# Gated cross-attention block: fp8 output in quarters, row scaling shared with ScalarE, output projection in two banks, one reciprocal moved ahead of a copy

## The edit

- The row scaling `ya` is done half on VectorE and half on ScalarE, with a factor `rsy` that GpSimd computes.
- Three of the four mean matmuls of `wq1` stand ahead of the transposes of `yu`, the fourth behind the product; the transposed residual `yd` moves behind the product, and one filler matmul is gone.
- The product `Z` is in three parts (128, 128 and 256 columns) in three banks. ScalarE takes the size of part 0 while VectorE scales part 1, then they swap; ScalarE does both for part 2.
- ScalarE copies the means `wmean` behind `xht`.
- The output projection goes to two banks of 256 columns, and each half of `x3` waits for its own.
- The last block's transposes use banks `SC[2]` and `SC[3]`.
- `sums(5)` stands ahead of `probt_copy(BANKS + 3)` in VectorE's queue.

```diff
-        WO, LG, LOWT, ELT = SC[0], PT[0], SC[1], SC[2]
+        LAST = [[SC[2], SC[1]], [SC[2], SC[3]]]
+        WO, LG, LOWT, ELT = [SC[0], SC[1]], PT[0], SC[1], SC[2]
...
-        Y, YQT, Z, XHT, XLT, UP = [SC[1], SC[0]], [PT[0], PT[1]], [A, SC[2]], [SC[1], SC[0]], [A, O], [A, PT[1]]
+        Y, YQT, Z, XHT, XLT, UP = [SC[1], SC[0]], [PT[0], PT[1]], [A, O, SC[2]], [SC[1], SC[0]], [A, O], [A, PT[1]]
+        ZCOLS = [slice(0, P), slice(P, HALF), slice(HALF, DM)]
...
             if n % BANKS == BANKS - 1:
-                return SC[(n - 1 - h // (BH // 2)) % S_BANKS][:, at]
+                return LAST[n // BANKS][h // (BH // 2)][:, at]
...
-                    pe.wait_ge(S["probs"], 2 * BANKS - S_BANKS + 1)
-                last = mm(WO[:, :], o1[:, rep, :], wo1[:, rep, :], start=rep == 0, stop=rep == REP - 1)
-                if rep == REP - 1:
-                    last.then_inc(S["wo_mm"], 1)
+                    pe.wait_ge(S["probs"], 2 * BANKS - S_BANKS + 2)
+                for h in range(2):
+                    last = mm(WO[h][:, 0:HALF], o1[:, rep, :], wo1[:, rep, h * HALF:(h + 1) * HALF], start=rep == 0,
+                              stop=rep == REP - 1)
+                    if rep == REP - 1:
+                        last.then_inc(S["wo_mm"], 1)
...
             pe.wait_ge(S["zeroed"], 6)
-            wq1_mean_mm(0)
-
-            for c in range(NCH):
-                pe.wait_ge(S["yd"], c // 2 + 1)
-                mm(XHT[c // 2][:, c % 2 * P:(c % 2 + 1) * P], yd[:, c * P:(c + 1) * P], ident, start=c % 2 == 0, stop=False)
-            warm(1, A)
+            for c in range(NCH - 1):
+                wq1_mean_mm(c)
...
-            for h in range(2):
-                for c in range(NCH):
+
+            def z_mm(part, chunks):
+                at = ZCOLS[part]
+                for c in chunks:
                     pe.wait_ge(S["yqt"], c // 2 + 1)
-                    last = mm(Z[h][:, 0:HALF], yqt[:, c, :], wq8[:, c, h * HALF:(h + 1) * HALF], start=c == 0,
-                              stop=c == NCH - 1)
-                last.then_inc(S["z_mm"], 1)
-
-
-            for c in range(1, NCH):
-                wq1_mean_mm(c)
+                    last = mm(Z[part][:, 0:at.stop - at.start], yqt[:, c, :], wq8[:, c, at], start=c == 0, stop=c == NCH - 1)
+                    if c == NCH - 1:
+                        last.then_inc(S["z_mm"], 1)
+
+            z_mm(0, (0, 1))
+            z_mm(1, (0, 1))
+            z_mm(0, (2, 3))
+            z_mm(1, (2, 3))
+            z_mm(2, (0, 1, 2, 3))
+
+
+            for c in range(NCH):
+                pe.wait_ge(S["yd"], c // 2 + 1)
+                mm(XHT[c // 2][:, c % 2 * P:(c % 2 + 1) * P], yd[:, c * P:(c + 1) * P], ident, start=c % 2 == 0, stop=False)
+            wq1_mean_mm(NCH - 1)
...
                 act.wait_ge(S["yd"], h + 1)
+                if h == 1:
+                    act.wait_ge(S["rsy"], 1)
+                    act.activation(ya[:, at], yd[:, at], ACT.Copy, scale=rsy[:, 0:1]).then_inc(S["ya_late"], 1)
                 act.activation(ym[:, at], yd[:, at], ACT.Abs, scale=rs[:, 1:2]).then_inc(S["ym"], 1)
...
-            act.wait_ge(S["z_mm"], 1)
-            act.activation(za[:, 0:HALF], Z[0][:, 0:HALF], ACT.Abs, scale=fac[:, F_SIZE:F_SIZE + 1]).then_inc(S["za"], 1)
-            act.activation(zs[:, 0:HALF], Z[0][:, 0:HALF], ACT.Copy, scale=fac[:, F_OUT:F_OUT + 1]).then_inc(S["zs"], 1)
-            act.wait_ge(S["zs_late"], 1)
-            act.activation(za[:, HALF:], Z[1][:, 0:HALF], ACT.Abs, scale=fac[:, F_SIZE:F_SIZE + 1]).then_inc(S["za"], 1)
+            for part in range(3):
+                act.wait_ge(S["z_mm"], part + 1)
+                if part == 1:
+                    act.wait_ge(S["zs_dve"], 1)
+                at = ZCOLS[part]
+                act.activation(za[:, at], Z[part][:, 0:at.stop - at.start], ACT.Abs, scale=fac[:, F_SIZE:F_SIZE + 1])\
+                    .then_inc(S["za"], 1)
+            act.activation(zs[:, HALF:], Z[2][:, 0:HALF], ACT.Copy, scale=fac[:, F_OUT:F_OUT + 1]).then_inc(S["zs"], 1)
...
-            act.wait_ge(S["wq1_mean"], 1)
-            act.activation(wmean[:, :], WQ1_MEAN[:, :], ACT.Copy).then_inc(S["wmean"], 1)
             for h in range(2):
                 act.wait_ge(S["xht_mm"], h + 1)
                 act.activation(xht[:, 2 * h:2 * h + 2, :], XHT[h][:, 0:HALF].rearrange("p (c i) -> p c i", c=2),
                                ACT.Copy).then_inc(S["xht"], 1)
+            act.wait_ge(S["wq1_mean"], 1)
+            act.activation(wmean[:, :], WQ1_MEAN[:, :], ACT.Copy).then_inc(S["wmean"], 1)
...
-            dve.tensor_scalar(ya[:, :], yd[:, :], rs[:, 1:2], 1.0 / FP8_SHIFT, ALU.mult, ALU.mult).then_inc(S["ya"], 1)
+            dve.tensor_scalar(ya[:, 0:HALF], yd[:, 0:HALF], rs[:, 1:2], 1.0 / FP8_SHIFT, ALU.mult, ALU.mult)\
+                .then_inc(S["ya"], 1)
             dve.wait_ge(S["ya"], 1)
             for h, at in enumerate(halves):
+                if h == 1:
+                    dve.wait_ge(S["ya_late"], 1)
...
-            dve.wait_ge(S["z_mm"], 2)
-            dve.tensor_scalar(zs[:, HALF:], Z[1][:, 0:HALF], fac[:, F_OUT:F_OUT + 1], None, ALU.mult)\
-                .then_inc(S["zs_late"], 1)
-            dve.wait_ge(S["zs"], 1)
-            dve.wait_ge(S["zs_late"], 1)
+            for part in (1, 0):
+                if part == 1:
+                    dve.wait_ge(S["z_mm"], 2)
+                else:
+                    dve.wait_ge(S["za"], 1)
+                dve.tensor_scalar(zs[:, ZCOLS[part]], Z[part][:, 0:P], fac[:, F_OUT:F_OUT + 1], None, ALU.mult)\
+                    .then_inc(S["zs_dve"], 1)
+            dve.wait_ge(S["zs_dve"], 2)
             for h, at in enumerate(halves):
-                dve.wait_ge(S["za"], h + 1)
+                dve.wait_ge(S["za"], h + 2)
+                if h == 1:
+                    dve.wait_ge(S["zs"], 1)
...
             row_max(BANKS + 6)
+            sums(5)
             probt_copy(BANKS + 3)
-            sums(5)
             row_max(BANKS + 7)
...
-            dve.wait_ge(S["wo_mm"], 1)
             dve.wait_ge(S["x2m"], 1)
-            for at in halves:
-                dve.scalar_tensor_tensor(out=x3[:, at], in0=WO[:, at], scalar=gain[:, 1:2], in1=x2m[:, at], op0=ALU.mult,
-                                         op1=ALU.add).then_inc(S["x3"], 1)
+            for h, at in enumerate(halves):
+                dve.wait_ge(S["wo_mm"], h + 1)
+                dve.scalar_tensor_tensor(out=x3[:, at], in0=WO[h][:, 0:HALF], scalar=gain[:, 1:2], in1=x2m[:, at],
+                                         op0=ALU.mult, op1=ALU.add).then_inc(S["x3"], 1)
...
             root(1)
+            pool.wait_ge(S["rs"], 2)
+            pool.tensor_scalar(rsy[:, :], rs[:, 1:2], 1.0 / FP8_SHIFT, None, ALU.mult).then_inc(S["rsy"], 1)
```

More of the change, by code:

```diff
@@ L104, in flamingo_block @@
         prob = sb("prob", [P, P_BUFS, BH, P]); probt = sb("probt", [P, 2, BH * P])
-        yd = sb("yd", [P, DM]); ya = sb("ya", [P, DM]); ym = sb("ym", [P, DM]); yt = sb("yt", [P, DM])
+        yd = sb("yd", [P, DM]); ya = sb("ya", [P, DM]); rsy = sb("rsy", [P, 1]); ym = sb("ym", [P, DM]); yt = sb("yt", [P, DM])
         yu = sb("yu", [P, DM], BF16); yqt = sb("yqt", [P, NCH, P], BF16)
@@ L148, in flamingo_block @@
              oraw oraw_dve o0t_mm rec0 on0 on0t_mm
-             gelu wog g0 y_mm bnx yd ya ym yt yu yqt_mm yqt z_mm za zs zs_late zt zu zq x2m x2
+             gelu wog g0 y_mm bnx yd rsy ya ya_late ym yt yu yqt_mm yqt z_mm za zs zs_dve zt zu zq x2m x2
              xht_mm xht q1_mm q1 o1 wo_mm x3 xlt_mm xlt lg_mm low_mm lg nml el elt_mm rl gup lowt lst up_mm xo out"""
@@ L752, in last_probt_copy @@
                 dve.wait_ge(S["pv"], n - 1)
-                dve.tensor_copy(probt[:, n % 2, 0:middle], SC[(n - 1) % S_BANKS][:, 0:middle])
+                dve.tensor_copy(probt[:, n % 2, 0:middle], LAST[n // BANKS][0][:, 0:middle])
                 dve.wait_ge(S["probt_mm"], n + 1)
                 dve.wait_ge(S["probt"], n)
-                dve.tensor_copy(probt[:, n % 2, middle:], SC[(n - 2) % S_BANKS][:, middle:]).then_inc(S["probt"], 1)
+                dve.tensor_copy(probt[:, n % 2, middle:], LAST[n // BANKS][1][:, middle:]).then_inc(S["probt"], 1)
             def row_max(n):
```

## The computation

```python
x = x + tanh(g_xattn[0]) * L0_xattn(layernorm(x), ctx, mask, ...)   # 8 heads, 4 windows of 128, gelu, projection
x = x + tanh(g_ffn[0]) * L0_ffn(layernorm(x), w, ...)
x = x + tanh(g_xattn[1]) * L1_xattn(layernorm(x), ctx, ...)          # 32 query heads on 8 key heads of 16, projection wo
x = x + tanh(g_ffn[1]) * L1_ffn(layernorm(x), A, B, Wr, br)          # 8 low-rank experts, softmax routing

def L0_ffn(x, w, input_scale, weight_scale, output_scale):
    q = lambda v, s: clip(v / s, -448, 448).astype(float8_e4m3fn)
    out = einsum('bsk,nk->bsn', q(x, input_scale) * input_scale, q(w, weight_scale) * weight_scale)
    return q(out, output_scale) * output_scale
```

## Baseline

| | before |
|---|---|
| median of 3 runs | 69.78 us (69.54 to 69.83) |
| the profiled execution: its time | 69.71 us |
| its span, slowest core (core 6) | 67.7 us |
| spans of the 8 cores | 67.0 to 67.7 us |
| busy: TensorE | 58.3 us, 86% |
| busy: VectorE | 47.1 us, 70% |
| busy: ScalarE | 40.3 us, 60% |
| busy: GpSimd | 29.8 us, 44% |
| chain that ended last | TensorE 58%, VectorE 18%, ScalarE 12%, issue 5%, GpSimd 3% |

### Profiler output for the unedited kernel

How to read it: one execution, slowest core, us unless ns; L and a number is a source line. 1 busy time by engine, 2 the same in 40 slices (tenths; PEclk the granted TensorE clock), 3 DMA queues, 4 the chain that set the end, 5 groups by cost and what they waited for, 6 DMA issues and landing times.

```text
span 67.7 us, 1344 instructions; the slowest of 8 cores (67.0 to 67.7 us)
## 1 busy us (share of the span) xinstructions
PE 58.3 (86%) x443; PEld 36.4 (54%) x445; DVE 47.1 (70%) x123; ACT 40.3 (60%) x148; POOL 29.8 (44%) x48
## 2 busy tenths in 40 slices
PE   4999997699979798995999999579995998989830
PEld 1332665657536367972647979464654454349410
DVE  0084789959798995998499738958987954093550
ACT  0710309999996969979698014999999411031100
POOL 6411021798998999881000610376759500003000
PEclk9999999999999999999999999999999999999999
DMA  0798989998997000000000000000000000000004
GB/s 0 236 108 128 155 329 412 410 344 178 260 332 295 27 5 0 0 0 0 10 0 0 0 0 0 0 0 0 0 10 0 0 0 0 0 0 0 0 1 154
DMA packets 2183, 5.74 MB, mean 85 GB/s; under 512 B 383, under 2 KB 832, under 8 KB 1922
## 3 DMA queue, kind: packets, MB, share of 16 engines
q1 hardware_dynamic: 1886, 5.52, 28.8%
q10 hardware_dynamic: 292, 0.15, 0.8%
HBM read 5.41 MB, written 0.26 MB: 84 GB/s over the span
## 4 chain that ended last, share of the span: by engine, by line
PE 58%; DVE 18%; ACT 12%; issue 5%; POOL 3%; DVEq 1%; POOLq 0%
PE SC L195 8%; PE PT L250 7%; PE SC L217 6%; ACT prob L554 6%; PE SC L381 6%; PE SC L349 4%; DVE probt L771 4%; POOL prob L975 3%; DVE nmax L760 3%; ACT prob L552 3%; PE O L291 2%; PE A L195 2%; PE SC L231 2%; PE A L367 2%; PE A L291 2%
## 5 line engine op out<-in xcount | busy, mean ns | idle before, releaser
L554 ACT ACTIVATE prob<-SC,nmax 128x128 f32<-128x128 f32 x32 | 11.3, 445 | 2.3 <-DVE nmax L760 2.3
L760 DVE TENSOR_REDUCE nmax<-SC 128x4 f32<-128x512 f32 x16 | 10.6, 684 | 2.5 <-PE SC L217 1.3
L250 PE MATMUL PT<-w,prob 128*128 128x128 f32 x56 | 9.2, 286 | 2.4 <-POOL prob L975 1.9
L552 ACT ACTIVATE prob<-SC,nmax 128x128 f32<-128x128 f32 x32 | 9.2, 467 | 2.0 <-DVE nmax L760 2.0
L771 DVE COPY probt<-PT 128x512 f32<-128x512 f32 x14 | 9.5, 683 | 1.3 <-PE PT L250 1.2
L975 POOL TENSOR_TENSOR prob<-prob,prec 128x512 f32<-128x512 f32 x7 | 7.2, 1041 | 6.5 <-DVE prec L765 6.5
L970 POOL TENSOR_TENSOR rs<-ve,halfm 128x1 f32<-128x1 f32 x4 | 2.3, 585 | 16.8 <-DVE ve L699 16.6
L554 ACT ACTIVATION_READ_ACCUMULATOR prob<-SC,nmax 128x1 f32 x32 | 9.1, 285 | 0.0
L250 PEld LDWEIGHTS PT<-w,prob 128*128 128x128 f32 x56 | 5.9, 140 | 5.8 <-POOL prob L975 2.9
L195 PE MATMUL SC<-warm_src 128*128 128x512 bf16 x12 | 5.3, 632 | 0.9 <-POOL warm_src L1012 0.9
L217 PE MATMUL SC<-k,q 64*128 64x256 f32 x32 | 4.3, 399 | 0.5 <-ACT prob L552 0.5
(11 more groups left out here) (189 smaller groups left out, 126.2 us busy)
## 6 DMA issues: line engine op xcount, KB each, us to landing
wf<-in_wf SPq DMA_DIRECT2D x2, 512.0 KB, 8.5
wq<-in_wq SPq DMA_DIRECT2D x1, 1024.0 KB, 10.7
wo<-in_wo SPq DMA_DIRECT2D x1, 1024.0 KB, 13.6
wkv<-in_wkv SPq DMA_DIRECT2D x1, 512.0 KB, 10.0
wlow<-in_wlow SPq DMA_DIRECT2D x1, 272.0 KB, 13.6
x<-in_x SPq DMA_DIRECT2D x1, 256.0 KB, 2.8
ctxn<-in_ctxn SPq DMA_DIRECT2D x1, 256.0 KB, 8.4
ctxt<-in_ctxt SPq DMA_DIRECT2D x1, 256.0 KB, 10.6
```

Source lines behind the costliest of these rows:

```text
L250: last = pe.transpose(probt_bank(n, h), prob[:, n % P_BUFS, h, :], ident)
L552: last = act.activation(out, src, ACT.Exp, bias=nmax[:, n, h:h + 1])
L554: last = act.activation(out, src, ACT.Exp, bias=nmax[:, n, h:h + 1], accum_out=psum_[:, n - BANKS, h:h + 1])
L760: dve.tensor_reduce(nmax[:, n, :], SC[n % S_BANKS][:, :].rearrange("p (h j) -> p h j", h=BH), AX_X, ALU.max, negate=True).then_inc(S["nmax ...
```

## Timing with the edit

Run time stayed within half a per cent, down by 0.43%.

| | before | after |
|---|---|---|
| median time | 69.81 us | 69.50 us |
| ratio, 95% interval | | 0.9957 (0.9945 to 0.997) |
| longest span of the 8 cores, median | 67.8 us | 67.3 us |
| time less the longest span, median | 2.0 us | 2.2 us |
| span of the profiled core | 67.7 us | 67.3 us |

The change gains 0.43%, 0.30 us, where 1.0 us was forecast. The spans are 0.5 us shorter, and 0.2 us of that is lost outside them.

A forecast was written before the change was run, and what follows sets the result against it. Two stretches were taken to set the end: the fp8 product and block 13. With the output projection, 0.55 + 0.40 + 0.05 = 1.0 us off 69.78 us gave 68.8 us, range 68.2 to 69.5 us.

The forecast's parts named there:

- The step on block 13: Second attention: reciprocal ahead of the copy, GpSimd's multiplication starts near 50.27 us, not 50.77 us, TensorE moving along; 0.4 us.
- The step on the fp8 product: First attention: moved mean chunks and quarters read crosswise let the clip end and transposed sum start near 35.3 us; 0.55 us.
- The other half of that step: TensorE's queue at the fp8 product: two of three mean chunks, 0.86 us each, leave the place behind the product.
- The step on the row scaling: Ahead of the fp8 product: half a tile leaves VectorE, about 0.2 us less there, some 0.37 us more on ScalarE.
- the term of 0.55 us: The gain forecast at the fp8 product: the transposed sum starts 0.55 us earlier, near 35.3 us in place of 35.86 us.
- The step on the two banks: Output projection: residual sum starts 0.43 us earlier, but fillers hold TensorE until 60.02 us, so only 0.05 us counted.

## Afterwards

### Why the prediction was wrong in its size

**What caused the measured gain.** One line: in VectorE's queue, the reciprocal that block 13 of the attention needs now stands ahead of a copy for block 11. With that line alone moved, the kernel before went from 69.8 to 69.34 us (ratio 0.9925, 0.9904 to 0.9946), and its longest span from 67.8 to 67.35 us. The whole change has the same span, 67.3 us, but takes 69.5 us. All the rest of the change, without that line, left the span at 67.7 us. So the rest gains at most 0.1 us inside the spans. Outside them it costs 0.2 us with the line moved and 0.9 us without.

**The step on block 13 was right.** The prediction said that GpSimd's multiplication of block 13, which started at 50.77 us behind a reciprocal that waited for a copy of 0.69 us, would start near 50.27 us, and that TensorE would carry 0.4 us of that to the end. It started at 50.35 us, and the last residual sum came 0.47 us earlier, measured from a common mark in the first attention.

**The step on the fp8 product failed; 0.55 us was put at what was 0.09 us.** The product is read in parts of 128 columns, each by ScalarE for its sizes and by VectorE for its scaled values, crosswise: each engine takes one part while the other takes the other, then they swap. The prediction took such a reading for about 0.28 us and put the second rounding at 34.1 us and the end of the clip at 35.3 us. They came at 34.49 and 35.69 us. Two things went wrong in that term:
- The time that counts was mis-sized. Two readings of 128 columns on one engine do start 0.27 to 0.29 us apart, but the other engine has to wait for the end of one, and a reading took ScalarE 0.37 us and VectorE 0.35 us, where 256 columns had taken 0.47 and 0.48 us.
- Crosswise reading is a series. ScalarE's size of part 1 has to wait until VectorE is done with that part's bank. After the product of part 1 come 0.35 us of VectorE, a gap of 0.10 us, 0.37 us of ScalarE and a gap of 0.10 us (32.77, 33.12, 33.22, 33.59, 33.69 us). Before, one operation of 0.48 us stood there, behind a product that came 0.36 us later. The first rounding started at 33.69 us in place of 33.70 us. With VectorE's scaled values taken from a tile in SBUF, so that no bank was shared, the first rounding started 0.30 us earlier against the mark, and the transposed sum as well. There VectorE did not wait for the product either; by the rows, 0.18 us of the 0.30 us is the sharing, an estimate. The time of that kernel stayed at 69.8 us all the same; in its trace the output store of one core took 3.6 us in place of 1.8 or 1.9 us.

The other half of that step was right, but of no use by itself. Two chunks of matmuls left the place behind the product, 1.06 us of transposes of the residual came in, and TensorE was free at 35.16 us in place of 35.90 us. It then waited for the clip. Before, the clipped result was there at 35.71 us, with 0.14 us of hand-over behind it: two limits within 0.05 us. Counted from the mark to the last residual sum, and against the kernel with the reciprocal alone moved, TensorE's new order with the clip as late as before gained nothing (38.26 us both). The early clip with TensorE's old order gained 0.14 us (38.12 us), and the two together 0.37 us (37.89 us). The last two are the kernels with the scaled values from SBUF.

On the turn-taking the Trainium skill, "PSUM — Partial Sum Buffer", section "PSUM bank collisions raise a hardware error", says that two engines may not touch the same bank and quadrant at once, reads against reads included. The kernel's waits agree with that rule; what happens without them was not tried.

**The step on the row scaling was mis-sized.** Doing half of `ya` on ScalarE was to take 0.2 us off VectorE, within the term of 0.55 us. The start of the last rounding of yu moved from 31.11 to 31.14 us with the mark 0.07 us later, so it gained 0.04 us: VectorE's half took 0.35 us instead of 0.49 us for the whole, but the rounding then had to wait for ScalarE's sizes (29.26 + 0.51 = 29.77 us, rounding at 29.88 us). And TensorE, with the means now ahead, took up the transposes only at 31.54 us, so that even that was of no use. The last was foreseen (near 31.4 us).

**The step on the two banks was right.** The prediction gave 0.05 us, because the fillers hold TensorE. The residual sum started at 58.42 us, 0.76 us earlier, of which 0.41 us came from ahead of it, and the transposes behind the fillers moved only by these 0.41 us. With two of the four fillers gone, the changed kernel took 69.08 us (ratio 0.9892), and its spans were 0.45 us shorter. Whether the kernel with one bank would gain from fewer fillers was not tried; from the rows I estimate about 0.1 us.

**What the sum did not hold.** The changed kernel takes 2.2 us beyond its longest span, the one before 2.0 us; with the reciprocal put back it is 2.9 us. I guessed at instruction fetches, because the changed kernel fetches 0.02 MB more at its end, in all 8 cores. That guess found no support. In the profiled executions the kernel with two fillers had no such fetch and still 2.2 us, and the kernel with 2.9 us had it in only five cores. With 24 more TensorE instructions the fetch came in two cores, and the time beyond the span stayed near 2.0 us. The cause stays open.

### What to carry to other kernels

Before work is taken off one limit of a meeting point, read both sides of it: here TensorE's queue and VectorE's clip arrived within 0.05 us of each other, and moving one alone gained 0.00 or 0.14 us, both together 0.37 us. When two engines swap PSUM banks, count the series, with the whole duration of each piece and 0.10 us at each hand-over, and not the distance between starts on one engine; here the swap gained nothing over one longer operation. A cheap operation that feeds a long chain (0.18 us of reciprocal ahead of 1.04 us on GpSimd and then TensorE) belongs ahead of a longer copy that has slack. A part of a change that shortens nothing can still cost: by the medians the one-line move alone was 0.16 us faster than the whole change, though their intervals just touch.

### What the runs showed of the hardware

- Half the columns cost about three quarters of the time: 128 columns from PSUM took 0.37 us on ScalarE and 0.35 us on VectorE, 256 columns 0.47 and 0.48 us. Two in a row on one engine start sooner than that: 0.27 us (ScalarE) and 0.29 us (VectorE) apart for 128 columns.
- A long output store and an instruction fetch beside it fell together. In the two kernels with scales from SBUF ScalarE's store of 128 KB took 3.6, 2.8 and 2.8 us in the three cores where a fetch of 0.02 MB fell into the microsecond from 64 us, and 1.8 to 2.0 us in the 13 others. The Trainium skill, "Runtime: NRT & Kernel Launch", section "Instruction fetch mechanics", says that engines stream their programs in blocks of 16 KiB over DMA while they run, and calls the cost of a block boundary mostly hidden. The size agrees with the 0.02 MB in the trace. That the fetch causes the long store is shown only by their falling together.
- The time outside the spans is nearly the same in most executions of a program and differs between programs: 2.0, 2.2 and about 2.9 us (once 3.7 us) for kernels that differ in the order of two VectorE instructions or in a few dozen TensorE instructions. A comparison of spans alone would have called the kernel with the reciprocal put back equal to before, where it was 1.3% slower.
